# Fused cross-attention and FFN kernel: slots and prologue ordered anew, and the division moved behind the regrouping

**Profiler page.** One profiled execution on the slowest core, in us unless ns is written; L12 is line 12 of the kernel. 1 busy time (PEld: TensorE's weight loads), 2 busy tenths in 40 slices (PEclk: granted clock), 3 DMA queues, 4 the chain that ended last, 5 costly groups with the idle time before them and its releaser, 6 DMA issues.

```text
span 259.0 us, 7898 instructions
## 1 busy us (share of the span) xinstructions
PE 187.1 (72%) x3250; PEld 126.8 (49%) x3250; DVE 169.9 (66%) x446; ACT 148.4 (57%) x229; POOL 101.9 (39%) x106
## 2 busy tenths in 40 slices
PE   1695768296979298949984996789699469467182
PEld 0242453165667266746664565656557346343141
DVE  1963767959758777977796879595687554353301
ACT  4494392453756367655855774668569539633032
POOL 1710001545428344734463455344547535730100
PEclk9997556868557779956996799599979959959869
DMA  6154222022142123304220222022210001011011
GB/s 234 70 168 120 63 61 83 9 63 63 27 128 70 37 73 99 87 5 132 78 84 8 63 71 78 12 62 78 70 57 18 19 22 53 18 27 39 15 43 40
DMA packets 20683, 16.50 MB, mean 64 GB/s; under 512 B 10652, under 2 KB 17448, under 8 KB 20648
## 3 DMA queue, kind: packets, MB, share of 16 engines
q1 hardware_dynamic: 20264, 15.79, 19.9%
q10 hardware_dynamic: 384, 0.21, 0.3%
HBM read 5.11 MB, written 2.10 MB: 28 GB/s over the span
## 4 chain that ended last, share of the span: by engine, by line
DVE 28%; PE 20%; issue 19%; POOL 16%; DMA 7%; SPq 5%; ACT 3%; POOLq 1%; DVEq 0%
POOL p_lo L308 11%; DVE normed L446 7%; DVE row_max L460 5%; SPq L195 5%; POOL rstd L289 5%; PE ps_c L713 5%; DMA attn<-attn_q 3%; PE ps_a L633 2%; PE ps_s L657 2%; DVE x_all L507 2%; PE ps_s L684 2%; DMA q_stack<-q_lo 2%; DVE stats L432 2%; PE ps_c L628 2%; PE ps_a L628 2%
## 5 line engine op out<-in xcount | busy, mean ns | idle before, releaser
L308 POOL TENSOR_TENSOR p_lo<-probs,p_hi 128x512 f16<-128x512 f32 x64 | 77.1, 1207 | 84.4 <-ACT p_hi L377 84.0
L460 DVE TENSOR_REDUCE row_max<-ps_s 128x8 f32<-128x512 f32 x64 | 43.5, 684 | 21.4 <-PE ps_s L657 21.1
L374 ACT ACTIVATE probs<-ps_s 128x512 f32<-128x512 f32 x64 | 38.3, 598 | 8.9 <-PE ps_s L684 7.3
L446 DVE TENSOR_SCALAR normed<-x_all,mean_var,rstd 128x128 f32<-128x128 f32 x64 | 28.2, 501 | 18.3 <-POOL rstd L289 18.3
L713 PE MATMUL ps_c<-normed_t,weights_sb 128*128 128x512 f32 x58 | 38.0, 743 | 1.6 <-ACT h_q L362 1.4
L377 ACT ACTIVATE p_hi<-ps_s 128x512 f16<-128x512 f32 x64 | 37.9, 593 | 0.0
L657 PE MATMUL ps_s<-k_stack,q_stack 96*64 96x64 f16 x1024 | 31.3, 213 | 5.9 <-DMA q_stack<-q_lo 3.0
L684 PE MATMUL ps_s<-q_stack,k_stack 98*64 98x64 f16 x1024 | 31.9, 212 | 0.5 <-DMA q_stack<-max_rows 0.5
L657 PEld LDWEIGHTS ps_s<-k_stack,q_stack 96*64 96x64 f16 x1024 | 25.8, 129 | 10.5 <-DVE row_max L460 4.9
L703 PEld LDWEIGHTS ps_pv<-v_lo,p_hi 128*128 128x128 f16 x256 | 22.4, 102 | 14.9 <-issue 14.4
L703 PEld LDWEIGHTS ps_pv<-v_hi,p_hi 128*128 128x128 f16 x256 | 23.4, 102 | 11.5 <-issue 7.8
(11 more groups left out here) (69 smaller groups left out, 283.5 us busy)
## 6 DMA issues: line engine op xcount, KB each, us to landing
x_all<-in_x SPq DMA_DIRECT2D x8, 256.0 KB, 3.3
ctx_all<-in_ctx_t SPq DMA_DIRECT2D x8, 256.0 KB, 3.6
k_stack<-k_hi SPq DMA_DIRECT2D x16, 128.0 KB
q_stack<-q_hi SPq DMA_DIRECT2D x16, 128.0 KB
attn<-attn_q SPq DMA_DIRECT2D x64, 32.0 KB
out<-x_all SPq DMA_DIRECT2D x8, 256.0 KB, 2.3
k_stack<-k_lo SPq DMA_DIRECT2D x8, 128.0 KB
q_stack<-q_lo SPq DMA_DIRECT2D x8, 128.0 KB
```

Of the source, the lines that this page charges most:

```text
L308: nc.gpsimd.tensor_tensor(p_lo[:, c % 4], probs[:, c % 2], p_hi[:, c % 4], ALU.subtract).then_inc(p_lo_done, 1)
L374: nc.scalar.activation(probs[:, c % 2], ps_s2[:, c % 2], ACT.Exp, scale=HD ** -0.5).then_inc(p_done, 1)
L446: last = nc.vector.tensor_scalar(normed[n][:, j], x_tile(g, j), mean_var[n][:, j, 0:1], rstd[n][:, j:j + 1], ALU.subtract, ALU.mult)
L460: nc.vector.tensor_reduce(row_max[:, n // 2, 8 * (n % 2):8 * (n % 2) + 8], ps_s1[:, n % 2].rearrange("p (h k) -> p h k", h=8), AX_X, ALU.m ...
```

**Old kernel.**

| what | value |
|---|---|
| median of 3 runs | 260.03 us (259.01 to 266.17) |
| the profiled execution | 261.43 us, span 259.0 us |
| PE, DVE, ACT, POOL busy | 187.1, 169.9, 148.4, 101.9 us |
| granted TensorE clock, mean | 0.807 |
| second-pass scores, first and last start | 44.8 and 230.2 us |
| probs and p_hi, one exponential each | 598 and 593 ns, 64 each |
| h_q (ReLU), one | 688 ns |

**Reference program.**

```python
# x, ctx: (64, 64, 128) f32; 16 heads of 8 features; FFN 128 -> 512 -> 128
Q, K, V = proj(layernorm(x), Wq, bq), proj(ctx, Wk, bk), proj(ctx, Wv, bv)
attn = einsum('bhqd,bhkd->bhqk', Q, K) * 8 ** -0.5
attn = where(mask, 0, softmax(where(mask, -inf, attn)))
x = x + einsum('bhqk,bhkd->bhqd', attn, V).transpose(0, 2, 1, 3).reshape(64, 64, 128)
h = quantize_4_3(relu(layernorm(x) @ w1.T + b1))
x = x + quantize_5_10(h @ quantize_4_3(w2).T + quantize_5_10(b2))
```

**Modification.** The 16 slots of the prologue are written out as straight code on every engine, in another order; the high parts of keys and queries are loaded into the stacks ahead of the low parts; GpSimd fills the third key stack; the PE filler matmuls read a tile of their own and are placed differently. In the loop, projections, transposes, FFN steps and normalizations take other slots. ScalarE copies the product with the values, its ones column included, out of PSUM (attention_out); nine columns per head are regrouped, and VectorE takes the sums, their reciprocals and the division inside add_attention, for two tiles at once. The FFN result is added to x two slots later, save for the last group.

The diff is cut to its core:

```diff
-        attn_q = sb("attn_q", [128, 2, 2, 4, HP * HD], F32)
-        attn = sb("attn", [128, 2, 2, D], F32)
+        p_sum = sb("p_sum", [128, 2 * H], F32)
+        p_inv = sb("p_inv", [128, 2 * H], F32)
+        attn_q = sb("attn_q", [128, 2, 2, 4, HP * VC], F32)
+        attn = sb("attn", [128, 2, 2, H * VC], F32)
         def key_bank(g):
 
-            return ps_c if g < 2 else ps_a
+            return ps_c[:] if g < 2 else ps_a[:]
+
+        def value_bank(g):
+
+            return ps_pv[:, 0] if g == 0 else ps_a[:]
 
         def chunks_ahead(t):
 
-            return {-8: (0,), -7: (1,), -6: (2,), -5: (3,), -4: (4,), -3: (5,), -2: (6,), -1: (7,),
-                    0: (8,), 1: (9,), 2: (10,), 3: (11, 12), 4: (13, 14), 5: (15,)}.get(
-                        t, (t + LEAD,) if 0 <= t < NC - LEAD else ())
-
-        def maxima_slot(g):
-
-            return -1 if g == 0 else CH * (g - 1) + 5
+            return {0: (), 1: (8, 9), 2: (10, 11), 3: (12,), 4: (13, 14), 5: (15,)}.get(
+                t, (t + LEAD,) if t < NC - LEAD else ())
...
+            def load_terms(rows, part_of, terms, signal):
+                for t in terms:
+                    load(rows[ROW_TERMS + t:ROW_TERMS + TERM_STEP * HD:TERM_STEP], part_of[:], signal)
 
...
             def load_queries(g):
                 if g < STACKS:
                     sp.wait_ge(q_set[g], 1)
                 sp.wait_ge(q_hi_ready, g + 1)
+                load_terms(q_stack[g % STACKS], q_hi[g % 2], (0, 1), q_stack_in[g % STACKS])
                 sp.wait_ge(q_lo_ready, g + 1)
-                load_terms(q_stack[g % STACKS], q_hi[g % 2], q_lo[g % 2], (0, 0, 1), q_stack_in[g % STACKS])
+                load_terms(q_stack[g % STACKS], q_lo[g % 2], (2,), q_stack_in[g % STACKS])
...
-                    sp.wait_ge(x1_done, 2 * (g - 1) + two + 1)
+                    sp.wait_ge(scaled_done, 2 * (g - 1) + two + 1)
                 for heads in range(2):
                     for half in range(2):
-                        load(part(attn, half)[:, two, :, heads * S:(heads + 1) * S],
-                             part(attn_q, heads)[:, two, :, 2 * half + heads], attn_in)
+                        load(part(attn, half)[:, two, :, heads * HP * VC:(heads + 1) * HP * VC],
+                             part(attn_q, heads)[:, two, :, 2 * half + heads], attn_in[two])
...
+            load_keys(0)
+            load_queries(0)
             sp.wait_ge(bv_set, 2)
             load(bv_rows[:], bv_parts[:].rearrange("p t j d -> p t (j d)"), bv_in)
             load_x(2)
             load_ctx(2)
+            load_keys(1)
+            load_x(3)
+            load_ctx(3)
+            load_max_rows(0)
+            load_queries(1)
+            load_x(4)
+            load_ctx(4)
...
+            inverse_deviation(1, 0)
+            pool.wait_ge(halves_in, 16)
+            for half in range(2):
+                nc.gpsimd.tensor_copy(k_stack[2][:, half * HP:(half + 1) * HP].rearrange("p h (b s) -> p (h b) s", s=S),
+                                      halves_sb[:, 128 + S:128 + 2 * S].unsqueeze(1)
+                                      .broadcast_to([128, HP * 2 * PAIRS, S])).then_inc(k_set[2], 1)
...
-                if group(i + 3) and (t == -1 if i == -1 else n == 2):
+                if t == 0:
+                    inverse_deviation(2, 0)
+                if group(i + 3) and n == 3:
...
+            def attention_out(g, j):
+                act.wait_ge(pv_ps, 2 * (PAIRS * g + j + 1))
+                if g > 0 and j % 2 == 0:
+                    act.wait_ge(attn_in[j // 2], 64 * g)
+                nc.scalar.copy(attn_q[:, j // 2, j % 2].rearrange("p b (h c) -> p b h c", c=VC),
+                               ps_pv[:, j % 2, 0:HP * 4 * VC].rearrange("p (h b c) -> p b h c", b=4, c=VC)).then_inc(attn_q_done, 1)
...
-            for t in range(FIRST, LAST):
+            keys_high(0)
+            normed_out(0, 0, ps_a)
+            queries_high(0)
+            fill_keys(1, 0, HP)
+            keys_high(1)
+            normed_out(1, 0, ps_a)
+            queries_high(1)
+            values_high(0)
+            fill_keys(1, HP, H)
+            max_rows_out(0)
+            values_high(1)
+            for t in range(LAST):
                 i, n = t // CH, t % CH
-                if 0 <= t < NC:
+                if t < NC:
                     exponentials(t)
-                if group(i + 2) and n == 0:
-                    keys_high(i + 2)
-                if group(i - 2) and n == 0:
-                    hidden(i - 2, 1, up_bank(i - 2, 1))
+                if t == 0:
+                    keys_high(2)
+                if group(i) and n == 4:
+                    attention_out(i, 0)
+                if group(i) and n == 6:
+                    attention_out(i, 1)
+                if group(i - 1) and n == 0:
+                    attention_out(i - 1, 2)
+                if group(i - 1) and n == 2:
+                    attention_out(i - 1, 3)
+                if group(i - 2) and n < 4:
+                    hidden(i - 2, n, up_bank(i - 2, n))
...
-                if group(i + 1) and n == 5 and i >= 0:
+                if group(i + 1) and n == 6:
                     max_rows_out(i + 1)
-                if t == -1:
-                    max_rows_out(0)
...
+                if group(i - 1) and n == 7:
                     normed_out(i - 1, 1, ps_c)
-                if group(i - 1) and n == 7:
-                    hidden(i - 1, 0, up_bank(i - 1, 0))
+                if group(i + 3) and n == 7:
+                    keys_high(i + 3)
 
         @block.vector
...
-            def attention_out(g, j):
-                done = PAIRS * g + j + 1
-                dve.wait_ge(pv_ps, 2 * done)
-                if g > 0 and j % 2 == 0:
-                    dve.wait_ge(attn_in, 64 * (2 * (g - 1) + j // 2 + 1))
-                products = ps_pv[:, j % 2, 0:HP * 4 * VC].rearrange("p (h b c) -> p h b c", b=4, c=VC)
-                nc.vector.tensor_scalar(p_sum[:], products[:, :, :, HD].rearrange("p h b -> p (h b)"), 1e-30, None,
-                                        ALU.max).then_inc(sum_done, 1)
+            def add_attention(g, two):
+                done = 2 * g + two + 1
+                products = attn[:, two].rearrange("p j (h c) -> p (j h) c", c=VC)
+                dve.wait_ge(attn_in[two], 64 * (g + 1))
+                nc.vector.tensor_scalar(p_sum[:], products[:, :, HD], 1e-30, None, ALU.max).then_inc(sum_done, 1)
                 dve.wait_ge(sum_done, done)
                 nc.vector.reciprocal(p_inv[:], p_sum[:]).then_inc(inv_done, 1)
                 dve.wait_ge(inv_done, done)
-                nc.vector.tensor_tensor(
-                    attn_q[:, j // 2, j % 2].rearrange("p b (h d) -> p b h d", d=HD),
-                    products[:, :, :, 0:HD].rearrange("p h b d -> p b h d"),
-                    p_inv[:].rearrange("p (h b) -> p b h", b=4).unsqueeze(3).broadcast_to([128, 4, HP, HD]),
-                    ALU.mult).then_inc(attn_q_done, 1)
-
-            def add_attention(g, two):
-                dve.wait_ge(attn_in, 64 * (2 * g + two + 1))
+                nc.vector.tensor_tensor(attn_scaled[:], products[:, :, 0:HD],
+                                        p_inv[:].unsqueeze(2).broadcast_to([128, 2 * H, HD]),
+                                        ALU.mult).then_inc(scaled_done, 1)
+                dve.wait_ge(scaled_done, done)
                 xs = x_all[:, g * PAIRS + 2 * two:g * PAIRS + 2 * two + 2]
-                nc.vector.tensor_tensor(xs, xs, attn[:, two], ALU.add).then_inc(x1_done, 1)
+                nc.vector.tensor_tensor(xs, xs, attn_scaled[:].rearrange("p (j h) d -> p j (h d)", j=2),
+                                        ALU.add).then_inc(x1_done, 1)
...
+            def keys_low(g):
+                low_part(g, k_lo, k_lo_ready, bk_sb, k_hi, k_hi_ready, key_bank(g))
+
+            def queries_low(g):
+                low_part(g, q_lo, q_lo_ready, bq_sb, q_hi, q_hi_ready, ps_a[:])
+
+            nc.vector.memset(heat[:], 1.0).then_inc(heat_set, 1)
             norm_stats(0, 0, range(PAIRS))
             norm_variance(0, 0)
-            norm_apply(0, 0)
             set_key_mask()
             fill_first_keys()
-            for t in range(FIRST, LAST):
+            norm_apply(0, 0)
+            set_masks()
+            keys_low(0)
+            fill_queries(0)
+            queries_low(0)
+            norm_stats(1, 0, range(PAIRS))
+            norm_variance(1, 0)
+            fill_values(0)
+            norm_apply(1, 0)
+            keys_low(1)
+            for c in range(CH):
+                maxima(c)
+            negate_maxima(0)
+            queries_low(1)
+            fill_queries(1)
+            fill_values(1)
+            values_low(0)
+            norm_stats(2, 0, range(PAIRS))
+            norm_variance(2, 0)
+            values_low(1)
+            norm_apply(2, 0)
+            for t in range(LAST):
                 i, n = t // CH, t % CH
```

(158 more changed lines are left out.)

25 lines of the change are left out of this document (11 added, 14 removed).

**Forecast.** TensorE was taken to set the pace of the steady part, losing time mostly waiting for VectorE. The sum was 260 - 12 (waits) - 9 (prologue) + 1 (tail) = 240 us, range 229 to 251.

**After the run.** Run time went up by 3.9%.

The changed kernel took 269.59 us (median of 4 runs, 268.29 to 270.13), beside 260.46 us for the kernel before: a ratio of 1.039, 95% interval 1.031 to 1.048. It is slower by about 9 us, where 20 us less was forecast. The profiled execution took 270.13 us with a span of 268.1 us. Beside the experiments the kernel before was timed again: a median of 262.7 us (13 runs, 256.8 to 265.3) beside the first four experiments, and of 262.0 us (7 runs, 260.0 to 267.0) beside the last two, that is the second timing of the moved division and the kernel without division. The kernel after was not timed again, so its 269.6 us stand beside the 260.5.

A forecast was written before the change was run, and what follows sets the result against it.

The forecast's parts named there:

- 12 us leave VectorE: VectorE's division: 32 times three steps, 30.7 us, become 16 at about 1.15 us, so some 12 us less work.
- The gain of 12 us from three waits: Steady part: a bit under half of TensorE's 30 us waiting for maxima, low keys and normalized rows comes back.
- The gain of 9 us from the prologue: Prologue: first scores at 19 to 20 us, 16 more to the second pass, about 36 in all; 9 us saved.
- The stall in the first group: Slots 1 and 2: stall stays, since VectorE's fills of stack 2 still stand before the third group's low keys.
- The tail: End of kernel: an added copy and the division behind the last regrouping cost about 1 us more.
- The way to a slower kernel that was named: Slots 0 to 3: ScalarE's full slots stretch each group's four by 1 us, adding 32 us, 272 us; slower 0.03.
- The sign: Whole kernel: faster by over 2% given 0.93, within 2% 0.04, slower 0.03.

The follow-up runs named there:

- the first four experiments: Changed kernel with store moved behind queries (258.65 us), division put back (260.54 us), or GpSimd's fills held back (260.54 us); kernel before with division alone moved (273.74 us).

**Why the prediction was wrong.**

The forecast was 240 us, within 229 to 251; the change took the kernel from 260.5 to 269.6 us.

**The main cause is the division moved behind the regrouping.** In the kernel before, that part alone gave 273.7 us (ratio 1.041, interval 1.034 to 1.049) and 271.0 us when run again. In the changed kernel, putting it back alone gave 260.5 us instead of 269.6 (ratio to the kernel before 1.008, interval 0.998 to 1.017; beside the median of all runs of that kernel in the session, 262.7 us, it is 0.992). The copies on ScalarE are not to blame: with them, and with no division at all, the kernel before took 255.2 us, where it took 262.0 us with its own division and 271.0 us with the moved one.

**Step that failed first: "12 us leave VectorE".** The 16 divisions were estimated at 1.15 us each, 18.4 us in all, against 30.7 us for the 32 before. They took 8.4 + 5.7 + 9.5 = 23.6 us, so 7 us left and not 12. The normalizations grew from 28.2 to 37.3 us at the same count, 6.5 of the 9.1 us in the four that now ran beside GpSimd's fills in the prologue, and VectorE ended up at 174.8 us busy, not below its 169.9. The count of divisions was halved, but they were moved from PSUM, where they ran undisturbed beside GpSimd, to SBUF, where they don't. And a sum over busy time missed the place: before, the division stood ahead of the transfer, spread over slots 0, 2, 4 and 6. After, sums, reciprocals, scaling and add follow each other behind the transfer in slots 0 and 4, on the engine that owes TensorE the maxima, the low keys and the normalized rows next. With the division alone moved in the kernel before, and counted over the same work from group 2 on, that lengthened TensorE's waits for the maxima from 11.4 to 15.0 us and for the low keys from 3.0 to 4.9 us, which is 5.5 of the 6.5 us that this work lost; another 3.7 us came in the tail. The moved divisions took 22.2 us of VectorE there, and half of the 30.7 us would be 15.4, so an estimated 7 us of busy time is the slowing beside GpSimd. How much of the lost time is that slowing and how much the mere length of the chain was not taken apart.

**The gain of 12 us from three waits.** TensorE waited 30 us for VectorE's maxima, low keys and normalized rows between 50 and 200 us, and 12 us of that were to come back, since each got a later consumer or an earlier producer. The wait for the negated maxima did what was forecast, 13.0 to 4.6 us; that for the low keys went from 9.2 to 6.0 us, all of it now one stall in group 0. But the wait for the normalized rows rose from 7.8 to 13.5 us, and a new one of 11.9 us came up for the queries: 30.0 us became 36.0 us. The new one was overlooked in the diff. The add of the FFN result went two slots later, the store waits for it, and SyncE issues in program order, so keys, regrouping and queries of the next round waited too (SyncE waited 60.9 us for the FFN's add, against 15.7 before). With the store moved behind the queries, nothing else changed, the kernel took 258.7 us (ratio 0.984, interval 0.977 to 0.991), and TensorE's wait for the queries was gone. So the reordering was worth something and the queue took it away. With the division put back instead, that wait stayed, at 11.5 us between 60 and 230 us, and the kernel was still as fast as before: the late store by itself does not make it slower than the kernel before.

**The gain of 9 us from the prologue.** The first scores were to start at 19 to 20 us and the second pass 16 us later. The first half was right in direction and better than estimated: they start at 17.25 us instead of 23.1. The second was wrong: it took 27.4 us, and the second pass started at 44.7 us as before (44.8). The change gave GpSimd 7.13 us of fills, and beside them VectorE's four normalizations of group 1 took 7.58 us instead of 1.12. With the fills held back until these are done, the second pass started at 38.6 us, still 21.2 us behind the first scores, and the kernel took 260.5 us (ratio 0.989, interval 0.980 to 0.998).

**Smaller steps.** The stall in the first group, between its second and third exponentials, was said to stay; that distance grew from 6.5 to 9.1 us. The tail was said to cost 1 us more; from the sixth exponential of the last group to the end it took 36.7 us against 36.3, but 40.0 us with the division alone moved in the kernel before. The way to a slower kernel that was named, ScalarE overfull in the first four of a group's eight slots, did not happen: in the group that starts at 119.3 us these take 9.9 us, against 10.1 in the same group before. That its 272 us lie near the measured time is luck. The sign was wrong for a reason that was not named.

Each of three repairs alone (the division put back, the store moved, the fills held back) brings the changed kernel down by 9 to 11 us by the medians, which are of two sessions, and by 8 to 14 us by the ratios. They were not run together, and since they shorten partly the same waits, their sum is open.

**What to carry to other kernels.**

Before work is moved to save busy time, ask where it stands. Against the kernel that copied on ScalarE and did not divide, 32 divisions ahead of the transfer cost 7 us, and half as many, between the transfer's landing and what the bottleneck engine waits for, cost 16 us. Moving VectorE's reads from PSUM to SBUF, or giving GpSimd work beside them, changes VectorE's durations; take prices from rows with the same memory and the same neighbour. When a producer is moved to a later slot, look through every in-order queue that waits for it: one late store held up three unrelated loads.

**What the hardware showed that was not expected.**

VectorE's instructions stretch beside GpSimd according to where they read. The same sums, out of SBUF in the kernel after (duration ns min/median/max):

```profile
L531 DVE TENSOR_SCALAR p_sum<-attn x16: 173/270/955, 74.1 to 249.3; 128x32 f32<-128x32 f32 x16
L533 DVE RECIPROCAL p_inv<-p_sum x16: 352/353/354, 75.1 to 249.5; 128x32 f32<-128x32 f32 x16
```

and out of PSUM in the kernel before:

```profile
L493 DVE TENSOR_SCALAR p_sum<-ps_pv x32: 174/180/193, 62.0 to 236.9; 128x32 f32<-128x32 f32 x32
L496 DVE RECIPROCAL p_inv<-p_sum x32: 352/353/354, 62.2 to 237.2; 128x32 f32<-128x32 f32 x32
```

The longest sum grew from 193 to 955 ns. Of the 16 sums out of SBUF, the 5 that ran clear of GpSimd took at most 190 ns, the 11 beside it 683 ns on average; out of PSUM the 9 beside GpSimd took at most 193 ns. The reciprocal, with one SBUF input too, never moved, beside GpSimd or clear of it. Scaling with both inputs in SBUF took 424 to 1277 ns, against 424 to 426 out of PSUM, and four normalizations took 7.58 us instead of 1.12 beside 7.13 us of GpSimd copies, whose own time stayed the same. The Trainium skill, in "SBUF — State Buffer", section "Who interferes with whom", says that VectorE and GpSimd share one pair of SBUF ports as an exclusive lock, that tensor_scalar in a 2-port mode contends for it, as does an instruction with two SBUF inputs beside a GpSimd instruction that reads SBUF, and that a single SBUF input outside those modes does not. These rows agree, the reciprocal's constant 353 ns included; in which mode an instruction ran stands in no row.
